# ScalarE instead of VectorE multiplies a message's scalars by the edge direction, in the last attention loop

**Trace summary.** How to read it: one execution, slowest core, us unless ns; L and a number is a source line. 1 busy time by engine, 2 the same in 40 slices (tenths; PEclk the granted TensorE clock), 3 DMA queues, 4 the chain that set the end, 5 groups by cost and what they waited for, 6 DMA issues and landing times. The chain is left out here.

```text
span 8929.5 us, 158572 instructions
## 1 busy us (share of the span) xinstructions
PE 7045.3 (79%) x41668; PEld 5973.5 (67%) x41668; DVE 5955.9 (67%) x24801; ACT 4550.2 (51%) x14545; POOL 5509.9 (62%) x6658
## 2 busy tenths in 40 slices
PE   0303888888889889999989997788777777777777
PEld 0203777777777776777767776688666666666765
DVE  4403777777788875555666665566688888888873
ACT  0002666666666654555556665588644444444432
POOL 6877888888865535777567774244455555555540
PEclk9999999999999987999999997555588888888885
DMA  5332333333322211222222221122222222222220
GB/s 212 77 64 51 55 53 54 53 53 54 53 45 41 41 26 44 55 55 55 38 55 60 60 60 32 42 49 49 53 48 49 49 49 49 48 49 49 49 35 10
DMA packets 685141, 473.97 MB, mean 53 GB/s; under 512 B 312707, under 2 KB 641592, under 8 KB 684003
## 3 DMA queue, kind: packets, MB, share of 16 engines
q0 software_dynamic: 256000, 249.17, 15.5%
q1 hardware_dynamic: 418178, 188.98, 9.1%
q10 hardware_dynamic: 10078, 25.68, 0.8%
HBM read 364.19 MB, written 97.24 MB: 52 GB/s over the span
## 5 line engine op out<-in xcount | busy, mean ns | idle before, releaser
L1269 POOL DMA_INDIRECT l_edges_message<-target_table,l_edges_rows x880 | 1411.4, 1604 | 268.0 <-issue 267.7
L816 PE MATMUL l_edges_sums<-l_edges_prod,l_edges_hot 128*125 128x192 f32 (+1 forms) x7040 | 1172.8, 320 | 8.0 <-DVE l_edges_prod L875 7.7
L1516 ACT ACTIVATE l_edges_logits_turned<-l_edges_head_logits 12x256 bf16<-12x256 f32 (+1 forms) x440 | 164.2, 373 | 1830.6 <-PE l_edges_head_logits L1371 1830.6
L816 PEld LDWEIGHTS l_edges_sums<-l_edges_prod,l_edges_hot 128*125 128x125 f32 x7040 | 1087.9, 188 | 10.1 <-issue 9.6
L1259 POOL DMA_INDIRECT l_edges_message<-message_table,l_edges_rows x880 | 873.7, 993 | 349.0 <-issue 331.7
L729 POOL DMA_INDIRECT l_edges_message<-message_table,l_edges_rows x880 | 870.4, 989 | 253.3 <-issue 214.6
L1536 ACT ACTIVATE l_edges_vectors_by_y<-l_edges_message,l_edges_rows 128x96 f32<-128x96 f32 x2640 | 742.7, 360 | 462.1 <-DMA l_edges_message<-target_table,l_edges_rows 462.1
L778 ACT ACTIVATE l_edges_hot<-l_edges_hot,l_edges_rows 128x125 f32<-128x125 f32 x3080 | 936.8, 390 | 4.9 <-POOL l_edges_hot L741 4.9
L1358 PE MATMUL l_edges_dense<-l_edges_dense_v,l_edges_tensor_turned 128*128 128x128 f32 x5280 | 923.4, 321 | 0.0
L1358 PEld LDWEIGHTS l_edges_dense<-l_edges_dense_v,l_edges_tensor_turned 128*128 128x128 f32 x5280 | 837.2, 229 | 64.3 <-issue 61.7
L1334 PE MATMUL l_edges_turned<-k_consts,l_edges_tensor_product 128*128 128x128 f32 x5280 | 731.9, 284 | 110.9 <-ACT l_edges_tensor_turned L1486 95.0
(11 more groups left out here) (370 smaller groups left out, 18113.0 us busy)
## 6 DMA issues: line engine op xcount, KB each, us to landing
l_edges_rows<-rows_by_dst SPq DMA_DIRECT2D x660, 90.0 KB, 2.2
l_edges_message<-message_table,l_edges_rows POOLq DMA_INDIRECT x1760, 2.6
rows_by_dst<-front_pad_d SPq DMA_DIRECT2D x20, 990.0 KB, 17.8
l_radial_rows<-rows_by_dst SPq DMA_DIRECT2D x220, 90.0 KB
place_row_buffer<-in_edge_rows_dram SPq DMA_DIRECT2D x50, 328.1 KB
rows_by_src<-front_pad_s ACTq DMA_DIRECT2D x20, 759.0 KB, 12.5
l_edges_rows<-rows_by_src SPq DMA_DIRECT2D x220, 69.0 KB
l_edges_message<-target_table,l_edges_rows POOLq DMA_INDIRECT x880, 3.7
```

The source lines that it names most:

```text
L816: last = pe.matmul(out[0:PB, bank, col:col + n], hot[b][:, u, y, :], m, start=u == 0, stop=u == 1, skip_group_check=True)
L1269: pool.indirect_dma_start(out=msg[s][:, u, :], out_offset=None, in_=k.table_dst, in_offset=bass.IndirectOffsetOnAxis(ap=rows[s][:, u, R_DS ...
```

**Timings so far.**

| | before |
|---|---|
| time, median of 3 (lowest, highest) | 8935.36 us (8932.18, 8943.38) |
| time of the profiled execution | 8931.55 us, its span 8929.5 us |
| granted TensorE clock, mean | 0.871 |
| PE busy | 7045.3 us (79%) |
| VectorE busy | 5955.9 us (67%) |
| ScalarE busy | 4550.2 us (51%) |
| GpSimd busy | 5509.9 us (62%) |

**Reference program.**

```python
ms = src_s[edge_src] + dst_s[edge_dst]
mv = src_v[edge_src] + dst_v[edge_dst]
Y1 = SQ3 * rhat
o0a = w1 * ms
o0b = w4 * (jnp.einsum('eud,ed->eu', mv, Y1) / SQ3)
o1a = (w2 * ms)[:, :, None] * Y1[:, None, :]
o1b = w3[:, :, None] * mv
o1c = w5[:, :, None] * (jnp.cross(mv, Y1[:, None, :]) / SQ2)
ds = jnp.concatenate([o0a, o0b], axis=1)
dv = jnp.concatenate([o1a, o1b, o1c], axis=1)
ls, lv = _eq_lin(ds, dv, lin_ws, lin_bs, lin_wv)
# then: attention logits from ls, a softmax over the edges of a node, weighted sums
```

**Patch.** In the last attention loop (not in the first, which shares the code) VectorE no longer issues the one product `raw_b` by direction, 128x384, as the fourth of its products. ScalarE gets a stage `lift`, ahead of all its others in a round: six activations with a scale per partition (2 sub-groups by 3 components, 128x64 each) that read `raw_b` and write the same part of the product tile. It waits for the second product of the same group and for the turning of the group before. TensorE's turning now waits for `lifted` too, as does the next write of `raw_b` on VectorE and the reuse of the row buffer by the DMA.

```diff
-        S1 = 12 if first else 11
+        S1 = 12 if first else 10
...
+                    if not first:
+                        sp.wait_ge(lifted, g - DEEP + 1)
...
-                elif past(g, 3):
+                else:
+                    pe.wait_ge(lifted, g + 1)
+                if not first and past(g, 3):
                     pe.wait_ge(maxed, (g - 2) * heads)
                 turn(ten[0], turned1)
...
+            def lift(at):
+                g, s, r = at
+                act.wait_ge(tensored, g * S1 + 2)
+                if past(g, 1):
+                    act.wait_ge(turned1, g)
+                by_component(lambda u, i: ten[0][:, u, 128 + 128 * i:192 + 128 * i], lambda u: raw_b[:, u, :], R_V, s, lifted)
+
...
-                order = ((exps, 6), (exp_correction, 6), (vectors, 2), (evac_first, 3), (front, 2),
+                order = ((lift, 3), (exps, 6), (exp_correction, 6), (vectors, 2), (evac_first, 3), (front, 2),
                          (rows_of_logits, 4), (squash, 3))
...
+                if not first and past(g, 1):
+                    dve.wait_ge(lifted, g)
...
-                if not first:
-                    y = rows[s][:, :, R_U3:R_U3 + 3]
-                dve.wait_ge(tensored, g * S1 + 2)
-                add(dve.tensor_tensor(vec[:, :, :, 0:64], raw_b[:].unsqueeze(2).to_broadcast([128, 2, 3, 64]),
-                                      y.unsqueeze(3).to_broadcast([128, 2, 3, 64]), ALU.mult))
+                if first:
+                    dve.wait_ge(tensored, g * S1 + 2)
+                    add(dve.tensor_tensor(vec[:, :, :, 0:64], raw_b[:].unsqueeze(2).to_broadcast([128, 2, 3, 64]),
+                                          y.unsqueeze(3).to_broadcast([128, 2, 3, 64]), ALU.mult))
```

More of the change, by code:

```diff
@@ L1211, in body @@
                 if past(g, DEEP):
-                    sp.wait_ge(*((logited, (g - DEEP + 1) * S2) if first else
-                                 (tensored, (g - DEEP + 1) * S1)))
+                    sp.wait_ge(*((logited, (g - DEEP + 1) * S2) if first else (tensored, (g - DEEP + 1) * S1)))
+                    if not first:
+                        sp.wait_ge(lifted, g - DEEP + 1)
                 sp.dma_start(rows[s][:], view[ds(g, 1)].rearrange("a p u w -> p (a u) w"))\
```

**After the run.** The kernel now needs 2.1% more time.

The changed kernel takes 9124.74 us, median of 4 runs (9118.40 to 9127.88), the kernel before in the same comparison 8937.31 us (8932.18 to 8943.38). The ratio is 1.0209, with a 95% interval of 1.0196 to 1.0223: 187 us slower, or 0.85 us in each of the 220 rounds of the last attention loop.

A forecast was written before the change was run, and what follows sets the result against it. The prediction took a chain through VectorE, ScalarE and TensorE to close each round of the last attention loop. A delay of 0.7 us x 220 rounds = 150 us, with turning and clock cancelling, gave 9,085 us, range 9,015 to 9,160.

The forecast's parts named there:

- its chain: Last attention loop: a chain through VectorE, ScalarE and TensorE closes each round of about 10.2 us, no engine being full.
- VectorE's saved 0.55 us a round: VectorE's product in the last attention loop: removing it takes 0.55 us a round off VectorE, off the chain.
- The lift would take about 1.45 us: ScalarE, ahead of the exponentials: six added activations of 64 columns should take about 1.45 us a round.
- About 0.75 us of it would fill idle time: ScalarE from squash on: the lift fills 0.53 us idle before the correction and about 0.2 us more.
- 0.7 us would delay the round: ScalarE up to the evacuation: the lift's remaining 0.7 us or so delays vectors, evacuation and TensorE each round.
- The turning, starting later: TensorE's turning waits for the lift, starts about 1.5 us later, and may add a few tenths in some rounds.
- A clock that recovers: TensorE, less busy, may get back some clock from 0.84 granted, taken to cancel the turning's few tenths.
- The way to the other side: TensorE granted nearly full clock: its 5 us a round shortens by up to 0.8, about 8,910 us; chance of faster 0.05.

**Why the prediction was right in its chain and off in the clock.**

The main cause of the measured outcome: the six activations were put ahead of the exponentials, on the one stretch of ScalarE's program, from squash to the evacuation of the turned product, that lies on the chain closing each round. With the same lift moved to ScalarE's idle time, ahead of its copy of the turned logits, the kernel took 8935.89 us, ratio 1.0001 (0.9991 to 1.0010); with six activations that nobody reads in the lift's old place and VectorE's product kept, it took 9117.41 us, ratio 1.0201 (1.0184 to 1.0218), as slow as the change at 1.0209. About half of the 187 us is the delay on that stretch itself; the rest is TensorE's work, which ran at a lower clock in the mean once the round was delayed.

- **VectorE's saved 0.55 us a round would be worth nothing.** Right for the time: with the product left out on both engines the kernel took 8935.67 us, ratio 0.9999. VectorE mostly waited for ScalarE's copy of the logits at the end of its round anyway (110.3 us in 1,300 before, 191.2 us after). It is not so in every round: in 19 of 126 rounds before, those in which TensorE's work ran at the full clock, ScalarE's exponentials waited for VectorE. Leaving the product out shortened these, but 35 rounds of 126 were then of that kind, and long rounds, in which TensorE does most of its work at 1.2 GHz and which stand directly behind them, went from 19 to 34.
- **The lift would take about 1.45 us.** Right, 1.43 us from its start to that of the exponentials. It was scaled from six wider activations of the same round in the trace. The Trainium skill ("ScalarE: Activation LUTs", What ACT_TABLE_LOAD costs) has an activation take 186 ns plus 0.833 ns an element and 93 ns more for an operand given by pointer, and lets back-to-back ones overlap by about 93 ns, which gives an estimate of 0.24 us from start to start and 1.43 us for six. The trace agrees: one takes 0.33 us, and six took 1.43 us, 0.24 us from one to the next.
- **About 0.75 us of it would fill idle time, and 0.7 us would delay the round.** Right in kind; the second was too much. In an ordinary round the stretch from squash to the evacuation grew from 2.93 to 3.54 us, so 0.82 us went into idle time and 0.61 us delayed the round. Three idle activations (0.71 us) in that place cost nothing, 8934.83 us; six delayed the evacuation by 0.62 us and nine by 1.33 us in an ordinary round, so there is slack of about 0.8 us, and beyond it all counts in full. Over all rounds the stretch grew by 0.44 us in the mean, from 3.11 to 3.55, because in 19 of 126 rounds it had been 4.08 us before, and rounds of that kind no longer occur.
- **The turning, starting later, might add a few tenths in some rounds.** It added nothing measurable: six idle activations for which the turning does not wait cost as much as the change.
- **A clock that recovers would cancel that.** This is the step that failed. The forecast was that TensorE, idle for longer in each round, would be granted more of its clock. The granted clock fell, from 0.84 to 0.81 over 450 us. Rounds with TensorE's work at the full clock went from 19 of 126 to none, and long rounds, in which TensorE does most of its work at 1.2 GHz, from 19 of 126 to 28 of 116. The stretch from the evacuation to squash, which is TensorE's, grew by 0.39 us a round, from 7.13 to 7.52 us, with no work added to it.

The sum, from the two stretches of a round: 0.44 us on ScalarE's is 97 us in 220 rounds, and 0.39 us on TensorE's is 86 us, together 183 of the 187 us measured. The forecast put 0.7 us (154 us, taken as 150) on the first and nothing on the second. So it was right in where the delay arises, and that its total of 9,085 us came within 40 us of the 9124.74 measured is partly luck: a delay taken too large stood in for a clock term that was left out. The two are not independent, as the rounds at the full clock were also those with the long stretch on ScalarE, and how the 187 us would split if they had stayed no run shows.

The way to the other side, a clock so much better that it pays the delay back (about 8,910 us), is not only absent here: with nine idle activations TensorE idled longest, 3.31 us a round ahead of spreading the logits to the nodes, and had the lowest clock, 0.78.

**What to carry to other kernels.**

An engine that is idle half the time can still be the wrong place for work. Its stages run in the order of its program, so ask where in a round the idle time lies, and put the new work right after its input is ready and ahead of the longest wait, not at the head of the round. Here that choice alone was worth about 187 us. But moving the product at all was worth nothing: with it left out on both engines the time stayed at 8935.67 us, and the engine that was relieved mostly waited longer. Before work is taken off an engine, look for what its last instruction of the round waits for.

**What the runs showed of the hardware that was not expected.**

Every round at the full clock was followed by a long one at mostly half clock. In the kernel before, TensorE's work between the evacuation and the logits took 5.6 us in 19 of 126 rounds (granted clock 1.00), 7.2 us in 88 (about 0.76) and 8.7 us in 19 (about 0.61). Each of the 19 at the full clock stood directly ahead of one of the 19 long ones. So it was with three idle activations (18 and 18) and with the lift in ScalarE's idle time (24 and 24, at 6.3 us). With the product left out there were 35 and 34 in the 1,300 us read, and each of the 34 long ones followed one at the full clock. In the kernels that were slowed down no round had the full clock, and the long ones came without them: 28 of 116 with the change, 29 of 116 with six idle activations, 65 of 104 with nine.

In a long round of the kernel before TensorE did nothing from 7580.0 to 7582.2 us, and was granted 0.50 from 7582.2 to 7588.9 us while it was busy all the time, then the full 2.4 GHz:

```profile
7580.00:7582.20 2.20, 0.00 (x1) 0.00 (x1) 2.04 (x10) 2.20 (x7) 1.24 (x5) 0.97 0.10 26
7582.20:7588.90 6.70, 6.70 (x27) 6.23 (x28) 4.68 (x25) 0.48 (x2) 4.87 (x4) 0.50 0.22 40
7588.90:7592.00 3.10, 2.95 (x23) 2.31 (x21) 1.92 (x9) 1.98 (x8) 0.07 (x1) 1.00 0.41 72
```

The Trainium skill ("TensorE: Matmul & The Clock Gate", HAM oscillation — how this bites in real kernels) describes a kernel whose engine waits in each step of its loop and starts each step at half clock. The traces here agree for the long rounds, with 0.50 behind the idle gap, from 7582.2 to 7588.9 us here and from 7585.3 to 7592.1 us in the changed kernel. They differ for the others: behind a gap of 2.02 us the ordinary round from 7521.22 us on starts its work at the full clock and falls to half clock partway, 0.76 in the mean over 7.2 us.

The length of the gap alone doesn't decide which it will be. In the changed kernel the gap ahead of the spreading was 1.01 us both in the long round shown and in the ordinary one behind it, with 1.43 us ahead of the turning in both; the same four matmuls then took 0.95 us in the first and 0.65 us in the second:

```profile
7585.13 0.95 PE L1421 MATMUL l_edges_turned<-l_edges_logits_turned,l_edges_head_rows 24*125 24x256 bf16 x4 [1.01 <-ACT l_edges_tensor_turned L1489]
...
7597.45 0.65 PE L1421 MATMUL l_edges_turned<-l_edges_logits_turned,l_edges_head_rows 24*125 24x256 bf16 x4 [1.01 <-ACT l_edges_tensor_turned L1489]
```

And the change, with its idle time in two gaps of 1.39 and 1.01 us, had the same share of long rounds as six idle activations with one gap of 2.60 us.

In the slowed kernels a delay on ScalarE has so cost more than its length. Nine idle activations lengthened ScalarE's stretch by 1.15 us a round in the mean (253 us in 220) and TensorE's by 0.99 us (218 us), and cost 467 us. It also works the other way: with VectorE's product left out, rounds at the full clock became more frequent and the long ones with them (34 of 126 for 19), so that the mean stayed at 10.23 us. Why the long rounds follow those at the full clock in one set of kernels and come alone in the other, no run here settles.
